# Sums two tiles behind and one reduction at a tile's end, in a three-layer cross network

**Trace summary.** The page is one execution under the profiler, slowest core; times in us unless marked ns, Lnnn a source line. Parts: engine busy times, 40 slices in busy tenths (PEclk is TensorE's granted clock), DMA queues, the critical chain, the costliest instruction groups (busy, mean ns, idle before and its releaser), DMA issues.

```text
span 671.8 us, 10383 instructions
## 1 busy us (share of the span) xinstructions
PE 652.2 (97%) x2906; PEld 499.1 (74%) x2906; DVE 512.8 (76%) x1330; ACT 460.8 (69%) x1604; POOL 461.5 (69%) x437
## 2 busy tenths in 40 slices
PE   4899999999999999999999999999999999999998
PEld 3576768677797777768688686867779777777877
DVE  4389888889836788888883689888984678888880
ACT  3275869687745777869583595968774577786971
POOL 6788797978754587878783469797865468644540
PEclk9899999999999999999999999999999999999999
DMA  7528824050310321414140040504032032130000
GB/s 188 138 66 236 228 45 138 9 137 11 102 45 3 100 48 48 99 23 124 20 127 7 20 122 8 140 8 137 12 96 52 2 99 49 48 98 0 1 0 1
DMA packets 45967, 47.64 MB, mean 71 GB/s; under 512 B 17686, under 2 KB 30213, under 8 KB 45782
## 3 DMA queue, kind: packets, MB, share of 16 engines
q1 hardware_dynamic: 39279, 43.15, 23.1%
q0 software_dynamic: 5664, 1.38, 2.6%
q10 hardware_dynamic: 967, 2.46, 1.3%
HBM read 40.40 MB, written 5.24 MB: 68 GB/s over the span
## 4 chain that ended last, share of the span: by engine, by line
PE 93%; DMA 3%; SPq 1%; ACT 1%; POOL 1%; DVE 1%; issue 1%; ACTq 0%
PE ring L625 21%; PE ring L626 21%; PE ring L627 21%; PE cur_ps L664 14%; PE aux L683 5%; PE aux L677 5%; PE aux L695 2%; PE aux L643 1%; PE aux L700 1%; DMA eg<-tables,idx 1%; POOL eg L327 1%; PE cur_ps L652 1%; SPq L257 1%; DMA x_by_field<-eg 1%; DMA z<-x_by_field 1%
## 5 line engine op out<-in xcount | busy, mean ns | idle before, releaser
L373 ACT ACTIVATE prod<-ring,xr 128x128 f32<-128x128 f32 x1472 | 413.7, 375 | 128.5 <-PE ring L627 119.1
L522 DVE SCALAR_TENSOR_TENSOR prod<-ring,xr,prod 128x128 f32<-128x128 f32 x1024 | 285.9, 343 | 108.6 <-PE ring L627 87.8
L625 PE MATMUL ring<-w1hi,chi 128*128 128x512 f32 (+1 forms) x640 | 304.5, 476 | 0.9 <-DVE clo L508 0.9
L626 PE MATMUL ring<-w1lo,chi 128*128 128x512 f32 (+1 forms) x640 | 249.6, 390 | 0.0
L627 PE MATMUL ring<-w1hi,clo 128*128 128x512 f32 (+1 forms) x640 | 249.6, 390 | 0.0
L327 POOL DMA_INDIRECT eg<-tables,idx x177 | 191.5, 1082 | 48.9 <-issue 48.1
L625 PEld LDWEIGHTS ring<-w1hi,chi 128*128 128x128 f32 x640 | 120.5, 188 | 49.6 <-issue 22.1
L626 PEld LDWEIGHTS ring<-w1lo,chi 128*128 128x128 f32 x640 | 121.0, 189 | 47.6 <-issue 21.6
L627 PEld LDWEIGHTS ring<-w1hi,clo 128*128 128x128 f32 x640 | 120.3, 188 | 25.9
L336 POOL TENSOR_TENSOR prod<-prod 128x512 f32<-128x512 f32 x64 | 94.5, 1477 | 51.6 <-DVE prod L522 51.5
L339 POOL TENSOR_TENSOR prod<-prod 128x512 f32<-128x512 f32 x64 | 88.2, 1379 | 43.0 <-DVE prod L522 39.2
(11 more groups left out here) (65 smaller groups left out, 238.1 us busy)
## 6 DMA issues: line engine op xcount, KB each, us to landing
z<-x_by_field SPq DMA_DIRECT2D x105, 240.0 KB, 5.2
a<-x_by_field SPq DMA_DIRECT2D x15, 240.0 KB
x_by_field<-eg SPq DMA_DIRECT2D x30, 110.0 KB
eg<-tables,idx POOLq DMA_INDIRECT x177, 2.6
w_sb<-w SPq DMA_DIRECT2D x1, 2496.0 KB, 9.9
xbd<-xr SPq DMA_DIRECT2D x128, 10.0 KB
s_sb<-w ACTq DMA_DIRECT2D x3, 640.0 KB, 10.5
x_by_field<-eg SPq DMA_DIRECT2D x15, 100.0 KB
```

Source lines behind the costliest of these rows:

```text
L373: ins = nc.scalar.activation(prod[:, t % 2, FQ * k + i, :], bank(t, q)[:, i * H:(i + 1) * H], ACT.Copy, scale=xr[:, g % 2, n, f:f + 1])
L522: ins = nc.vector.scalar_tensor_tensor(out=v, in0=bank(t, q)[:, i * H:(i + 1) * H], scalar=xr[:, g % 2, n, f:f + 1], in1=v, op0=ALU.mult, ...
L625: nc.tensor.matmul(o, chi[:, g % 2, c], w1hi[:, w], start=True, stop=False)
L626: nc.tensor.matmul(o, chi[:, g % 2, c], w1lo[:, w], start=False, stop=False)
```

**Timings so far.**

| what | value |
|---|---|
| time, median of 3 runs (lowest to highest) | 673.06 us (671.47 to 674.4) |
| the profiled execution: its time, its span | 673.57 us, 671.8 us |
| mean granted clock of TensorE | 0.997 |
| busy: TensorE, VectorE, ScalarE, GpSimd | 97%, 76%, 69%, 69% |
| share of the ending chain on TensorE | 93% |
| VectorE's three joining sums, mean of each | 737, 558, 692 ns |
| two last sums of the last tile on VectorE | 426, 291 ns |
| end of the last fused products, end of the last sum | 651.85, 654.74 us |
| a quad's four fused products on VectorE | 1.13 us |
| gap between two gathers on GpSimd | 0.30 us |
| tiles on TensorE: first product, last product | 30.10, 651.03 us |

**Task.**

```python
e = stack([tbl_f[ids[:, f]] for f in range(39)], axis=1)        # 512 x 39 x 16
xk = x0 = e
for W in (f0, f1, f2):                                          # W: (39 * rows of xk) x 128
    z = einsum('bfd,bgd->bfgd', x0, xk).reshape(b, f * g, d)
    xk = einsum('bpd,pm->bmd', z, W)
    outs.append(xk)
z = sum(concatenate(outs, axis=1), axis=-1)                     # 512 x 384
h = relu(concatenate([z, dense_ctx], 1) @ W_top1 + b_top1)
h = relu(h @ W_top2 + b_top2)
y = h @ W_top3                                                  # 512 x 1
```

**Modification.**

`prod` gets a third buffer. GpSimd adds three times per tile, each sum into the next quad, and issues its gathers evenly, two of a tile's ahead of its third sum. VectorE ends a tile with one `tensor_reduce` over the eleven products left, placed after the second VectorE quad of the next tile. `contract_d` runs two tiles behind, after the seventh quad. `xbd` of group 0 is made by VectorE, x times a mask that a new small load brings, in place of eight DMA transfers. The third layer and the tower move to other places, some first-group steps come earlier, `s_sb` has one buffer in place of two, the last part of `w1` is loaded from ScalarE's queue, and `idx_raw` and `y_sb` share memory with `z0t`.

```diff
+NPROD = 3
-Z_AFTER = (6, 7, 8, 9)
-L2_AT, Z2_AFTER = 14, 8
-H1_AT, H1_AFTER = 17, 10
-H2_AT, H2_AFTER = 24, 14
-Y_AT, Y_AFTER = 31, 19
-HALF_Z_AFTER = (1, 2, 3, 4)
-Z_AFTER_0 = (9, 10, 11, 12)
+Z_AFTER = [(8, 9, 10, 11), (6, 7, 8, 9)]
+L2_AT, Z2_AFTER = 20, 11
+H1_AT, H1_AFTER = 21, 12
+H2_AT, H2_AFTER = 23, 13
+Y_AT, Y_AFTER = 28, 17
+S_AT, S_OUT_AFTER = 6, 4
+SUM1_AFTER = 1
+GATHERS_BEFORE = 2
+FIRST_Z_AFTER = (None, (1, 2, 3, 3))
+APART_AFTER = (5, 7, 8, 13)
...
             sp.wait_ge(xbd_zero, 1)
-            samples_apart(0)
...
             def early_sums(t):
-                v = prod[:, t % 2, :, :]
+                v = prod[:, t % NPROD, :, :]
                 pool.wait_ge(dve_done, t * len(DVE_Q) + 2)
-                nc.gpsimd.tensor_tensor(v[:, 0:4, :], v[:, 0:4, :], v[:, 4:8, :], ALU.add).then_inc(pool_step, 1)
+                nc.gpsimd.tensor_tensor(v[:, 4:8, :], v[:, 0:4, :], v[:, 4:8, :], ALU.add).then_inc(pool_step, 1)
                 pool.wait_ge(pool_step, t * 3 + 1)
                 pool.wait_ge(dve_done, t * len(DVE_Q) + 3)
-                nc.gpsimd.tensor_tensor(v[:, 0:4, :], v[:, 0:4, :], v[:, 8:12, :], ALU.add).then_inc(pool_step, 1)
-            def last_sums(t):
...
+                nc.gpsimd.tensor_tensor(v[:, 8:12, :], v[:, 4:8, :], v[:, 8:12, :], ALU.add).then_inc(pool_step, 1)
+            def fourth_sum(t):
+                v = prod[:, t % NPROD, :, :]
+                pool.wait_ge(pool_step, t * 3 + 2)
+                pool.wait_ge(dve_done, (t + 1) * len(DVE_Q))
+                nc.gpsimd.tensor_tensor(v[:, 12:16, :], v[:, 8:12, :], v[:, 12:16, :], ALU.add).then_inc(pool_step, 1)
...
             for t in range(NT):
                 early_sums(t)
-                if gathers(t)[0] < NG:
-                    gather(*gathers(t))
+                for g, slot in gathers(t)[:GATHERS_BEFORE]:
+                    gather(g, [slot])
                 if t < NT - 1:
-                    last_sums(t)
+                    fourth_sum(t)
+                for g, slot in gathers(t)[GATHERS_BEFORE:]:
+                    gather(g, [slot])
...
+            def first_samples_apart(n):
+                if n == 0:
+                    dve.wait_ge(const_in, 32)
+                dve.wait_ge(aux_out, AUX["R", 0, next(i for i, (lo, hi) in enumerate(FIRST) if lo <= n < hi)] + 1)
+                nc.vector.tensor_tensor(xbd[:, 0, n, :, :], xr[:, 0, n:n + 1, :].broadcast_to([P, TB, F1]),
+                                        own[:, :].rearrange("p (b o) -> p b o", o=1).broadcast_to([P, TB, F1]),
+                                        ALU.mult).then_inc(first_apart, 1)
...
-            def join(t):
...
-            def last_tile_sum():
...
+            def sum_products(t):
+                v = prod[:, t % NPROD, :, :]
                 dve.wait_ge(act_done, (t + 1) * len(ACT_Q))
+                if t < NT - 1:
+                    dve.wait_ge(pool_step, t * 3 + 3)
+                    lo = 12
+                else:
+                    dve.wait_ge(dve_done, NT * len(DVE_Q))
+                    dve.wait_ge(pool_step, t * 3 + 2)
+                    lo = 8
+                if t >= 2:
+                    dve.wait_ge(aux_mm, AUX["S", t - 2] + 1)
+                nc.vector.tensor_reduce(cur1[:, t % 2, :], v[:, lo:NSLOT, :].rearrange("p s m -> p m s"), AX.X,
+                                        ALU.add).then_inc(cur1_done, 1)
...
-                join(t)
-            last_tile_sum()
+                    if t and k == SUM1_AFTER:
+                        sum_products(t - 1)
+            sum_products(NT - 1)
...
-                if t:
-                    contract_d(t - 1)
+                    if t >= 2 and q == S_AT:
+                        contract_d(t - 2)
+            contract_d(NT - 2)
```

More of the change, by code:

```diff
@@ L30 @@
 SLOTS = (GB + COPIES - 1) // COPIES
-HB = GB // 2
-HC = GC // 2
-HSLOTS = (HB + COPIES - 1) // COPIES
+FIRST = [(0, GT // 2), (GT // 2, GT)]
+FSLOTS = [((hi - lo) * TB + COPIES - 1) // COPIES for lo, hi in FIRST]
 NJ = (F1 // 2 + 1) // COPIES
@@ L74, in pieces, with phase, before @@
 def pieces(g):
-    return [(0, GT // 2), (GT // 2, GT)] if g == 0 else [(0, GT)]
+    return FIRST if g == 0 else [(0, GT)]
+def phase(g, places):
+    return places[min(g, len(places) - 1)]
 def gathers(t):
[L81 to L86, removed]
+    def before(t):
+        first = (0, 4, 8, 11, 14)
+        return first[t] if t < len(first) else first[-1] + ((t - len(first) + 1) * SLOTS + GT - 1) // GT
+    return [(2 + i // SLOTS, i % SLOTS) for i in range(before(t), before(t + 1)) if 2 + i // SLOTS < NG]
 def nth(g):
@@ L94, in slots @@
 def slots(g):
-    first = 2 * HSLOTS + (g - 1) * SLOTS if g else 0
-    return range(first, first + (SLOTS if g else 2 * HSLOTS))
+    first = sum(FSLOTS) + (g - 1) * SLOTS if g else 0
+    return range(first, first + (SLOTS if g else sum(FSLOTS)))
 def piece(g, i):
@@ L105, in aux_order @@
 def aux_order():
-    order = [("R", 0), ("R half", 0)]
+    order = [("R", 0, 0)]
     for t in range(NT):
@@ L111, in aux_order, with build @@
         for at in range(n * NQ, (n + 1) * NQ):
+            if g == 0:
+                order += [("R", 0, i) for i in range(1, len(FIRST)) if at == FIRST_R_AT[i]]
             if at == (R_AT if g else R_AT_0) and g + 1 < NG:
-                order.append(("R", g + 1))
+                order.append(("R", g + 1, 0))
             if turn is not None:
                 order += [(x, turn) for x, a in (("L2", L2_AT), ("H1", H1_AT), ("H2", H2_AT), ("Y", Y_AT)) if a == at]
-        if t:
-            order.append(("S", t - 1))
-    return {x: i for i, x in enumerate(order + [("S", NT - 1)])}
+            if t >= 2 and at % NQ == S_AT:
+                order.append(("S", t - 2))
+    return {x: i for i, x in enumerate(order + [("S", NT - 2), ("S", NT - 1)])}
 AUX = aux_order()
-def build(nc, ids0, ids, table, eye, w0a, w0b, w1, w2, dense_t, wt1, bt1, wt2, bt2, wt3, out):
+def build(nc, ids0, ids, table, eye, apart, w0a, w0b, w1, w2, dense_t, wt1, bt1, wt2, bt2, wt3, out):
     with ExitStack() as ctx:
@@ L143, in build @@
         w2_sb = sb("w2_sb", [P, NF, H])
-        s_sb = sb("s_sb", [P, 2, F1, P])
-        w1_stage = s_sb[:, :, :, :].rearrange("p a f b -> p (a f b)")[:, 0:NF * H]
-        prod = sb("prod", [P, 2, NSLOT, H])
+        s_sb = sb("s_sb", [P, F1, P])
+        w1_stage = s_sb[:, :, :].rearrange("p f b -> p (f b)")[:, 0:NF * H]
+        prod = sb("prod", [P, NPROD, NSLOT, H])
         stage = prod[:, :, :, :].rearrange("p a s m -> p (a s m)")
@@ L150, in build @@
         w0_sb = sb("w0_sb", [KP, NJ * H])
+        z2t = sb("z2t", [P, P])
+        h1t = sb("h1t", [P, HID1 // P, P])
+        h2t = sb("h2t", [P, HID2 // P, P])
         ident = sb("ident", [KP, KP])
-        idx_raw = sb("idx_raw", [KP, 2, slots(NG - 1).stop], I32)
+        own = sb("own", [P, TB])
+        z0t = sb("z0t", [P, B])
+        idx_raw = z0t[0:KP, 0:2 * slots(NG - 1).stop].rearrange("p (a c) -> p a c", a=2).bitcast(I32)
         idx = sb("idx", [KP, slots(NG - 1).stop], I32)
-        eg = sb("eg", [KP, 2, 2 * HSLOTS * D])
+        eg = sb("eg", [KP, 2, slots(0).stop * D])
         a3 = sb("a3", [KP, 2, GC])
@@ L184, in build @@
         padded = sem("padded")
[L185 to L188, removed]
+        first_gathered = [sem(f"first_gathered{i}") for i in range(len(FIRST))]
+        first_out = [sem(f"first_out{i}") for i in range(len(FIRST))]
+        first_a3_in = [sem(f"first_a3_in{i}") for i in range(len(FIRST))]
+        first_b_in = [[sem(f"first_b_in{i}_{c}") for c in range(len(PAIRS))] for i in range(len(FIRST))]
+        first_apart = sem("first_apart")
         gathered = [sem(f"gathered{i}") for i in range(2)]
@@ L251, in samples_apart @@
                 u = g % 2
-                sp.wait_ge(aux_out, AUX["R" if g else "R half", g] + 1)
+                sp.wait_ge(aux_out, AUX["R", g, 0] + 1)
                 if g >= 2:
@@ L263, in _ @@
             sp.dma_start(ident[:, :], eye).then_inc(const_in, 16)
[L264 to L278, removed]
+            sp.dma_start(own[:, :], apart).then_inc(const_in, 16)
+            sp.dma_start(idx_raw[:, :, slots(0).stop:], ids).then_inc(rest_in, 16)
+            for i, (lo, hi) in enumerate(FIRST):
+                cols, m = slice(lo * P, hi * P), FSLOTS[i]
+                sp.wait_ge(first_gathered[i], m * 16)
+                for k in range(COPIES):
+                    n = min(m, (hi - lo) * TB - m * k) * D
+                    sp.dma_start(x_place(0, lo * P + k * m * D, n),
+                                 gathered_rows(0, k, sum(FSLOTS[:i]) * D, n)).then_inc(first_out[i], 16)
+                sp.wait_ge(first_out[i], COPIES * 16)
+                if i:
+                    sp.dma_start(a3[:, 0, cols], x_first(0, lo * P, hi * P)).then_inc(first_a3_in[i], 16)
                 for c, (j0, j1) in enumerate(PAIRS):
                     for j in range(j0, j1):
-                        if h or j % 2 == 0:
```

(181 more changed lines are left out.)

66 lines of the change are left out of this document (16 added, 50 removed).

**Estimate beforehand.** The prediction took TensorE to bound the kernel from 50 us to 650 us. It summed 673.06 - 1.2 (start) - 0.3 (end) + 0.5 (closer dense layers) = 672.1 us, range 668.8 to 675.0.

**Effect.** New time over old: 1.0985, so slower.

| what | before | after |
|---|---|---|
| time, median | 673.41 us | 739.12 us (737.18 to 741.07) |
| ratio, 95% interval | | 1.0985 (1.0956 to 1.1014) |
| span of the profiled execution | 671.8 us | 736.5 us |
| TensorE: busy, instructions, granted clock | 652.2 us, x2906, 0.997 | 663.4 us, x2906, 0.984 |
| VectorE, GpSimd busy | 512.8, 461.5 us | 549.9, 460.7 us |

The kernel became 66 us slower where I had forecast no change. The span grew by 64.7 us. TensorE has the same 2,906 products; it stands idle for 736.5 - 663.4 = 73.1 us in place of 671.8 - 652.2 = 19.6 us, and its busy time grew by 11.2 us. So 53.5 us are new waits and 11.2 us are a longer busy time for the same products.

What follows compares the result with a forecast made beforehand.

Steps and rivals of the forecast that it cites:

- That what VectorE and GpSimd do is off the path: From 50 us to 650 us: what the change takes off VectorE saves no time, as TensorE is busy throughout.
- A tile's reduction at 1.87 us: Per tile on VectorE: one reduction of 1,408 elements costs 1.87 us, about the 1.99 us of the three sums replaced.
- The rival: New VectorE-GpSimd loop: a strided reduction 1.5 us longer passes a tile's 9.7 us, giving 699 us; slower had chance 0.10.
- the ring at 8.6 us: Loop from a quad's fused products through two GpSimd sums, two gathers and the reduction back to VectorE, about 8.6 us.
- The start, 1.2 us to be won: In group 0: samples skip the SyncE queue and second-half products come earlier, taking away 1.2 us of TensorE's idle time.
- The end, 0.3 us: After the last product: one reduction of 15 x 128 elements, 2.55 us against 2.89 us, saves 0.3 us.
- The closer dense layers, 0.5 us lost: Second layer and dense layers stand closer: TensorE may wait 0.2 us for ScalarE in three turns, about 0.5 us added.

**Why the prediction was wrong.**

The main cause of the 66 us is a loop of waits, a ring, between VectorE and GpSimd that the new sums close: the reduction that ends a tile on VectorE, the next four fields (a quad) on VectorE, GpSimd's second sum, two gathers, GpSimd's third sum, next reduction. It turns in 9.03 us, where TensorE needs 7.39 us for a tile without the first layer's products. It bound in two of a group's four tiles: 25 of 63 reductions waited, 46.0 us in all. So VectorE was late with the pair products (products of x with itself, which TensorE needs for the first layer) and with emptying PSUM banks, TensorE waited for both, and a group of four tiles took 41.69 us in place of 36.11 us. Three edits that each relax the ring in another way gave most of the time back: the same reduction two quads later, where GpSimd is long done, 681.67 us; the same count of numbers read in line, which shortens the reduction, 683.68 us; the two gathers moved behind the third sum, so that no reduction but the last tile's waited, 691.01 us. With the old sums and all the rest of the change the kernel took 670.72 us.

- **That what VectorE and GpSimd do is off the path, as TensorE is busy for all of its time.** This step failed. It holds in the main for the work's amount: with the reduction moved, VectorE was busy as long as in the slow kernel (551.8 against 549.9 us) and 57 of the 66 us were gone. It fails for the order: a full TensorE before says nothing of a new chain of waits between two other engines on which its products depend. TensorE waited 33.0 us for the pair products and 17.4 us for emptied PSUM banks in the kernel after.
- **A tile's reduction at 1.87 us, by the rate of a reduction of 512 numbers (681 ns), as long as the sums it replaces.** Mis-sized: it took 2.66 us. The reduction that I scaled reads its 16 numbers per sum side by side, out of a PSUM bank; the new one reads SBUF and steps 512 bytes from each number of a sum to the next. Read in line, with all else the same, it took 1.61 us. The Trainium skill, page Advanced Engine Details and Errata, section SBUF Cachelines, says that lines are of 16 bytes and that another line on each access costs time; the trace agrees, with 2.66 against 1.61 us.
- **The rival: the ring at 8.6 us stays below the 9.7 us of a tile; should the reduction take 1.5 us longer, 699 us.** The ring was named rightly, and the bar that it was held against was wrong. 9.7 us is a mean over all tiles, the dense layers' time included; in the trace before, three of a group's four tiles took TensorE 7.39, 7.39 and 7.81 us and the fourth, with the first layer's products, 13.52 us. So a ring of 8.6 us was already too long for three tiles of four, with no longer reduction. The kernel whose reduction read in line bears this out: the reduction took 1.61 us, the ring turned in 7.97 us, well below 9.7 us, and the kernel still lost 10.7 us (683.68 against 672.99 us). And with a reduction only 0.8 us longer than I put, the time was 739 us, not 699.
- **The start, 1.2 us to be won.** Not in the way I said: in the kernel with the old sums put back the wait of 0.47 us is gone, but the wait for the next group's x is 1.4 us in place of 1.0 and the waits for pair products come to 2.0 us in place of 0.3. That kernel still gained 2.3 us (670.72 against 672.99 us). The clock at the start explains little of it: its profiled run had a mean granted clock of 1.00 in the first 30 us against 0.94 before, yet among runs with a clock of 1.000 over the whole span the medians are 670.51 us (seven runs) and 672.35 us (seven runs before). The profiles show the gain in a term that the prediction put at nothing: a group of TensorE without dense layers takes 35.91 us (289.25 to 325.16) in place of 36.09 us (295.20 to 331.29), with the same products. Which part of the change does this is not shown.
- **The end, 0.3 us.** The last reduction, over 1,920 numbers, took 3.41 us, where I had estimated 2.55 us, against 2.89 us for the five sums before; the sign was wrong, by the same rate.
- **The closer dense layers, 0.5 us lost.** Not seen: with the old sums put back, no wait of TensorE for ScalarE in the three turns is above 0.3 us.
- **Not foreseen: the clock.** TensorE's busy time grew by 11.2 us, and most of this is a granted clock that fell to a mean of 0.984 from 0.997: by these shares it lost 0.016 x 736.5 = 11.8 us in place of 0.003 x 671.8 = 2.0 us, an estimate of some 10 us. After a wait of 2.38 us a stretch of 4 us stood at 0.62, with products 0.42 us apart in place of 0.23 us. The Trainium skill, page TensorE: Matmul & The Clock Gate, section What's actually happening, says that the clock has an idle state of 1.2 GHz and a busy one of 2.4 GHz; the products in this stretch agree with a time at the lower one.

How the loss divides between the reduction's extra length and its wait for GpSimd can't be told, since the two don't add: of the same 66 us, 55 us came back with the extra length gone, 48 us with the wait gone and the reduction in its place, and 57 us with the reduction moved.

**What to carry to other kernels.**

When an engine that works through its instructions in order gets one that waits for a second engine, follow the waits round: if the second engine waits for what stands behind that instruction, there is a ring, and its turn must be held against the shortest tiles, with all that stands in it, not against a mean. Put such an instruction where its operand has long been ready; here moving one line by two quads was worth 57 us. And price a reduction by a row that has the same step through memory, not only the same operation.

**What the runs showed of the hardware.**

A reduction along a step of 512 bytes cost 2.66 us for 1,408 numbers and 3.41 us for 1,920; in line it cost 1.61 and 2.15 us. From these two lengths, the longer measured once per run, an estimate: each further number cost (3,414 - 2,663) / 512 = 1.47 ns at the long step against (2,154 - 1,613) / 512 = 1.06 ns, and the rest of the instruction about 0.6 us against 0.1 us. I had not expected the step to matter on VectorE with numbers of four bytes.
